# A cross-network tower on one core: the replicated fields loaded through two DMA queues

## The edit

ScalarE gets a function that loads the upper 64 partitions of a group of tiles of `x0_rep` on its own DMA queue. It is called at five places of each chunk, behind casts of layer 2 (groups 2, 4 and 6, for k = 3, 4 and the next chunk's k = 0) and of layer 1 (group 0, for the next chunk's k = 1 and 2). SyncE keeps the loads of the lower 64 partitions, and all loads of the first section. In the group k = 4, whose last tile has one field in both halves, that tile is loaded by one transfer over all 128 partitions; before, its lower half was part of the four-tile load and its upper half a transfer of its own.

```diff
--- before.py
+++ after.py
@@ -279,7 +279,7 @@
         h1_ready, h2_ready, y_ready = sem("h1_ready"), sem("h2_ready"), sem("y_ready")
         y_stored = sem("y_stored")
 
-        waited, pool_waited = sem("waited"), sem("pool_waited")
+        waited, pool_waited, act_waited = sem("waited"), sem("pool_waited"), sem("act_waited")
 
         N_CONSTS, N_WEIGHTS, TURNS = 11, 5, 2
         STORES, FIRST_STORES = 2, 3
@@ -292,6 +292,20 @@
         def gathered_in(r, n):
 
             return 16 * FIELDS * n if r == 1 else FIRST_ROWS + 16 * FIELDS * (n - 1)
+
+        def fields_from(chunk, field, outer, inner, n=1):
+
+            base = x0_dram[bass.ds(chunk, 1), 1 + field:2 + field, :]
+            return bass.AP(base.tensor, base.offset, [[outer[0] * COLS, outer[1]],
+                                                      [inner[0] * COLS, inner[1]], [1, n * COLS]])
+
+        def tiles_to(tensor, rows, at, n):
+            return tensor[rows, at:at + n, :].rearrange("p t c -> p (t c)")
+
+        def used(section, j, rel, tiles):
+
+            groups = section.find(2, rel).groups
+            return Counts(section, j).groups + max(g.n for g in groups if set(g.tiles) & set(tiles)) + 1
 
         block = ctx.enter_context(nc.Block())
 
@@ -314,15 +328,6 @@
                 sp.wait_ge(gathered[r], before)
                 sp.sem_inc(waited, 1)
                 sp.dma_start(ids_sb[:, r, :], ids[bass.ds(b * ROWS, ROWS), :]).then_inc(ids_loaded[r], 16)
-
-            def fields_from(chunk, field, outer, inner, n=1):
-
-                base = x0_dram[bass.ds(chunk, 1), 1 + field:2 + field, :]
-                return bass.AP(base.tensor, base.offset, [[outer[0] * COLS, outer[1]],
-                                                          [inner[0] * COLS, inner[1]], [1, n * COLS]])
-
-            def tiles_to(tensor, rows, at, n):
-                return tensor[rows, at:at + n, :].rearrange("p t c -> p (t c)")
 
             def store_x0(b):
                 sp.wait_ge(turned_taken, TURNS * (b + 1))
@@ -382,19 +387,13 @@
                     sp.sem_inc(waited, 1)
                 c = Counts(section, j).chunk + rel
                 at, loaded = x_slot(rel, 4 * k), x0_loaded[rel % 2][k]
-                sp.dma_start(tiles_to(x0_rep, slice(0, KEPT), at, 4),
-                             fields_from(c, 4 * k, (0, KEPT), (0, 1), 4)).then_inc(loaded, 16)
                 n = 3 if k == 4 else 4
-                sp.dma_start(tiles_to(x0_rep, slice(KEPT, 128), at, n),
-                             fields_from(c, TILES + 4 * k, (0, KEPT), (0, 1), n)).then_inc(loaded, 16)
+                for half in (0, 1) if section is FIRST else (0,):
+                    sp.dma_start(tiles_to(x0_rep, slice(KEPT * half, KEPT * (half + 1)), at, n),
+                                 fields_from(c, TILES * half + 4 * k, (0, KEPT), (0, 1), n)).then_inc(loaded, 16)
                 if k == 4:
-                    sp.dma_start(x0_rep[KEPT:128, at + 3, :],
-                                 fields_from(c, SHORT_K, (0, KEPT), (0, 1))).then_inc(loaded, 16)
-
-            def used(section, j, rel, tiles):
-
-                groups = section.find(2, rel).groups
-                return Counts(section, j).groups + max(g.n for g in groups if set(g.tiles) & set(tiles)) + 1
+                    sp.dma_start(x0_rep[:, at + 3, :],
+                                 fields_from(c, SHORT_K, (0, 2), (0, KEPT))).then_inc(loaded, 16)
 
             for dst, src in ((eye_sb[:], eye), (bias_sb[:, 0:1], bias0), (bias_sb[:, 1:2], bias1),
                              (bias_sb[:, 2:3], bias2), (row0_sb[:], row0)):
@@ -683,6 +682,21 @@
                 act.wait_ge(y_ready, t + 1)
                 act.dma_start(out_rows[bass.ds(t, 1), :], y_sb).then_inc(y_stored, 16)
 
+            def load_upper_x0(section, j, rel, k, before):
+
+                act.wait_ge(prod_ready, before)
+                act.sem_inc(act_waited, 1)
+                if k == 0 and rel % PER_BLOCK == 0:
+                    act.wait_ge(x0_stored, stored(2 * j + rel // PER_BLOCK))
+                    act.sem_inc(act_waited, 1)
+                at, n = x_slot(rel, 4 * k), 3 if k == 4 else 4
+                act.dma_start(tiles_to(x0_rep, slice(KEPT, 128), at, n),
+                              fields_from(Counts(section, j).chunk + rel, TILES + 4 * k, (0, KEPT), (0, 1), n)
+                              ).then_inc(x0_loaded[rel % 2][k], 16)
+
+
+            own_after, next_after = {(2, 2): 3, (2, 4): 4}, {(2, 6): (0,), (1, 0): (1, 2)}
+
             def section_scalar(section, j):
                 before = Counts(section, j)
                 for p in section.phases:
@@ -702,6 +716,15 @@
                             hi, slot = 2 * hi_slot(section, g), 2 * p_slot(section, g)
                             src = own_prod[:] if g.kind == OWN else prod[:, slot:slot + 2, :]
                             nc.scalar.copy(prod_hi[:, hi:hi + 2, :], src).then_inc(hi_ready, 1)
+                        rel = p.chunk + 1 if p.layer == 2 else p.chunk
+                        if section is LOOP or section is LAST and p is not section.phases[-1]:
+                            if (p.layer, g.i) in own_after:
+                                k = own_after[p.layer, g.i]
+                                load_upper_x0(section, j, rel, k, used(section, j, rel - 1, range(4 * k - 12, 4 * k - 8)))
+                            if not (section is LAST and rel == STEPS - 1):
+                                for k in next_after.get((p.layer, g.i), ()):
+                                    load_upper_x0(section, j, rel + 1, k,
+                                                  used(section, j, rel - 1, range(8 + 4 * k, 12 + 4 * k)))
                         if p.layer == 2 and g.i == 2 and prev.layer == 0:
                             take(section, j, prev)
                         if p.layer == 1 and g.i == 4 and prev.layer == 2:
```

## What the kernel has to compute

```python
e = stack([tbl_f[ids[:, f]] for f in range(39)], axis=1)      # (2048, 39, 16) = x0
xk = e
for W, b in ((w0, b0), (w1, b1), (w2, b2)):                   # W: (39, fields of xk, 128)
    z = relu(einsum('bhd,bkd,hks->bsd', e, xk, W) + b[None, :, None])
    if not last: xk, keep = z[:, :64], z[:, 64:]              # 64 go on, 64 are kept
    else:        keep = z
    direct.append(keep)
z = sum(concatenate(direct, axis=1), axis=-1)                 # (2048, 256)
h = relu(concatenate([z, dense_ctx], axis=1) @ W_top1 + b_top1)
y = relu(h @ W_top2 + b_top2) @ W_top3
```

## Baseline

| what | value |
|---|---|
| time, median of 3 (lowest to highest) | 2580.03 us (2567.26 to 2588.22) |
| the profiled execution: its own time / its span | 2578.11 us / 2576.3 us |
| TensorE matmuls busy | 2431.9 us (94%) |
| VectorE busy | 2069.6 us (80%) |
| GpSimd busy | 1934.3 us (75%) |
| ScalarE busy | 1214.4 us (47%) |
| moved by DMA, all queues | 507.19 MB, mean 197 GB/s |
| SyncE's DMA queue, time of its packets | 87.3% of 16 engines' span |
| chain that ended last, by what it runs through | GpSimd 28%, TensorE 28%, issue 22%, DMA 14% |
| of that chain: DMA into `shifts` from `x0_dram` | 9% |

### One profiled run, no edit

The page is one execution under the profiler, slowest core; times in us unless marked ns, Lnnn a source line. Parts: engine busy times, 40 slices in busy tenths (PEclk is TensorE's granted clock), DMA queues, the critical chain, the costliest instruction groups (busy, mean ns, idle before and its releaser), DMA issues.

```text
span 2576.3 us, 30984 instructions
## 1 busy us (share of the span) xinstructions
PE 2431.9 (94%) x7772; PEld 1449.2 (56%) x7772; DVE 2069.6 (80%) x1994; ACT 1214.4 (47%) x1426; POOL 1934.3 (75%) x1208
## 2 busy tenths in 40 slices
PE   3899999999999999999999999999999999899998
PEld 1455555655555555555555555655556556566564
DVE  3788886888868988788887988888986988878884
ACT  1254554445444555444544454454544545445452
POOL 7587786888868878787877877877886878765553
PEclk9999999999999999999999999999999999999999
DMA  7999997999979999899998999979998899979990
GB/s 202 213 206 198 209 210 166 215 201 205 206 163 214 212 208 208 182 206 209 215 215 176 207 197 207 215 174 212 210 211 195 201 197 210 201 168 214 201 206 11
DMA packets 136193, 507.19 MB, mean 197 GB/s; under 512 B 31157, under 2 KB 49053, under 8 KB 90669
## 3 DMA queue, kind: packets, MB, share of 16 engines
q1 hardware_dynamic: 115965, 499.61, 87.3%
q0 software_dynamic: 20000, 5.16, 1.9%
q10 hardware_dynamic: 16, 0.01, 0.0%
HBM read 496.85 MB, written 7.82 MB: 196 GB/s over the span
## 4 chain that ended last, share of the span: by engine, by line
POOL 28%; PE 28%; issue 22%; DMA 14%; SPq 4%; DVE 3%; ACT 1%; POOLq 0%; DVEq 0%; ACTq 0%
POOL prod_lo L469 16%; PE acc L819 14%; POOL emb L452 12%; DMA shifts<-x_dram 9%; DMA x_dram<-h 4%; PE acc L843 4%; PE acc L827 3%; PE acc L829 3%; DVE prod L601 3%; SPq L372 2%; PE spare L777 1%; ACT prod_hi L704 1%; PE spare L775 1%; SPq L388 0%; SPq L385 0%
## 5 line engine op out<-in xcount | busy, mean ns | idle before, releaser
L469 POOL TENSOR_TENSOR prod_lo<-prod,prod_hi 128x1024 fp32r<-128x1024 f32 x562 | 1332.2, 2386 | 459.6 <-ACT prod_hi L704 454.9
L601 DVE TENSOR_TENSOR prod<-x,x_rep 128x1024 f32<-128x1024 f32 x1152 | 1334.8, 1216 | 154.5 <-PE acc L843 73.1
L819 PE MATMUL acc<-prod,w_whole 128*128 128x512 f32 x2944 | 1402.1, 597 | 0.3
L704 ACT CAST prod_hi<-prod 128x1024 fp32r<-128x1024 f32 x562 | 588.8, 1048 | 764.6 <-DVE prod L601 637.0
L819 PEld LDWEIGHTS acc<-prod,w_whole 128*128 128x128 f32 x2944 | 559.2, 191 | 422.1 <-issue 349.8
L843 PE MATMUL acc<-prod_lo,w_hi 128*128 128x512 f32 x1316 | 641.2, 556 | 35.4 <-POOL prod_lo L469 35.4
L827 PE MATMUL acc<-prod_hi,w_hi 128*128 128x512 f32 x1316 | 596.8, 454 | 71.4 <-ACT prod_hi L704 71.1
L452 POOL DMA_INDIRECT emb<-table,ids_sb x585 | 558.0, 954 | 137.7 <-issue 117.2
L829 PE MATMUL acc<-prod_hi,w_lo 128*128 128x512 f32 x1316 | 522.5, 397 | 0.0
L843 PEld LDWEIGHTS acc<-prod_lo,w_hi 128*128 128x128 f32 x1316 | 246.8, 191 | 293.1 <-issue 210.4
L601 DVE TENSOR_TENSOR prod<-x,shifts 128x1024 f32<-128x1024 f32 (+1 forms) x192 | 194.9, 1043 | 229.5 <-DMA shifts<-x_dram 195.4
(11 more groups left out here) (49 smaller groups left out, 663.9 us busy)
## 6 DMA issues: line engine op xcount, KB each, us to landing
x_rep<-x_dram SPq DMA_DIRECT2D x576, 512.0 KB, 19.2
shifts<-x_dram SPq DMA_DIRECT2D x64, 1280.0 KB
x_rep<-x_dram SPq DMA_DIRECT2D x64, 384.0 KB
own_last_sb<-x_dram SPq DMA_DIRECT2D x64, 256.0 KB
shifts<-x_dram SPq DMA_DIRECT2D x64, 256.0 KB
shifts<-x_dram SPq DMA_DIRECT2D x256, 64.0 KB
own_sb<-x_dram SPq DMA_DIRECT2D x64, 256.0 KB
emb<-table,ids_sb POOLq DMA_INDIRECT x585
```

Source lines behind the costliest of these rows:

```text
L469: nc.gpsimd.tensor_tensor(prod_lo[:, p:p + 2, :], prod[:, p:p + 2, :], prod_hi[:, hi:hi + 2, :].bitcast(f32), ALU.subtract).then_inc(pool_ ...
L601: nc.vector.tensor_tensor(to, x.unsqueeze(1).to_broadcast([128, n, COLS]), operand, ALU.mult).then_inc(prod_ready, 1)
L704: nc.scalar.copy(prod_hi[:, hi:hi + 2, :], src).then_inc(hi_ready, 1)
L819: last = nc.tensor.matmul(z, w_whole[:, k, :], prod[:, ring + i, :], start=first and i == 0, stop=final and i == len(g.tiles) - 1)
```

## Timing with the edit

The kernel now needs 37.5% more time.

The changed kernel takes 3541.66 us (median of 4 runs, 3530.02 to 3550.37), the kernel before 2573.65 us beside it (median of 4, the three runs of the table above and one more). The ratio is 1.3754, with a 95% interval of 1.3662 to 1.3847. The profiled execution has a span of 3547.8 us against 2576.3.

What follows compares the result with a forecast made beforehand. The prediction took transfers to bound the kernel where the change acts; 2580 us, minus 130 of VectorE's wait, plus 20 for ScalarE's issues and 30 for TensorE, gave 2500 us, range 2410 to 2640.

Steps and rivals of the forecast that it cites:

- the sum: Whole kernel: 2580 us, minus 130 for VectorE's wait, plus 20 for ScalarE's issues, plus 30 for TensorE, gives 2500 us.
- The step from two queues that fill both halves at once to a rate from 207 towards 270 GB/s: Replicated loads, 5.1 MB per chunk: 24.6 us would become 18.9 at best; half counted on, 2.9 us per chunk.
- the lower of two rates seen before: Transfers through most of a chunk: about 207 GB/s, taken as due to replicated loads going to 64 partitions at a time.
- the 130 us credited: VectorE's wait for layer 0's fields: 130 of its 212 us were expected to go.
- 53 waits, read as 53 chunks: VectorE at layer 0's fields: idle for 212.2 us, said to be in 53 of 64 chunks.
- The way to slower named in the prediction: Next chunk's upper halves (1.5 MB) delay layer 0's fields 2 us per chunk at 207 GB/s: about 2700 us.
- The kernel is bound by its transfers where the change acts: Where the change acts, transfers were said to bound the kernel, with transfer engines over 90% busy in most slices.
- layer 0's fields are what is waited for: VectorE was said to idle 212.2 us for these fields, against 7.9 us for the replicated tiles.
- ScalarE's five issues per chunk, charged at 20 us: On ScalarE, 47% busy: five issues at 0.49 us, 2.5 us per chunk, delay some casts, adding 20 us.
- The 30 us charged for TensorE: TensorE, 94% busy, was expected to take back about 30 us of the gain.

## Looking back

### Why the prediction was wrong

**The main cause, which had no term in the sum.** The prediction did not mention the one-field tile's single transfer, and so took it as costing nothing. Its source repeats one row as 2 times 64, and that puts 128 packets of 2 KB on two transfer engines. In the changed kernel VectorE waited 608 us for the replicated tiles, 605 of them before the product that reads that tile, against 8 us before; and in a chunk looked at closely, 0.12 of the 16 engines, two, were busy when layer 0's last field landed. With nothing changed but the source to 16 times 8, the kernel took 2960.55 us instead of 3541.66: 581 of the 968 us lost (3541.66 against 2573.65); with 4 times 32 it took 3131.08. The two engines hold up not only their own tile. SyncE's next issues, of 64 KB each, went from 0.65 us to 1.39 in the median and up to 9.56, and layer 0's fields, queued behind, came late as well: VectorE's wait for them rose from 212 to 598 us. These two waits account for the whole loss.

The Trainium skill states the rule, on the page "DMA: Bandwidth & Descriptors", section "Why a DMA increments its semaphore by 16 and not by 1": a transfer runs on the largest number of engines, up to 16, that divides the slowest dimension (of size above one) of both sides. The trace agrees with it: two engines for 2 times 64 against 128 partitions. The time falls with the count too, 3541.66 us with 2, 3131.08 with 4 and 2960.55 with 16.

**The step from two queues that fill both halves at once to a rate from 207 towards 270 GB/s failed.** It took the lower of two rates seen before for the price of filling 64 partitions at a time. With the transfer on 16 engines, loads of the lower 64 partitions from one queue and of the upper 64 from the other, at once, moved 220 GB/s, loads of the upper 64 alone 212, and the kernel before, with the two in turn, 222. Both queues beside layer 0's fields moved 197 in the stretch looked at. The lower rate was not due to one half being filled at a time, so there was next to nothing to gain, and the 130 us credited never came: the wait that they were to shorten, 212 us, grew. (Its 53 waits, read as 53 chunks, are 45 before one product and 8 before another.) What the higher rate of the 1280 KB load is due to is not shown.

The Trainium skill's page "DMA: Bandwidth & Descriptors", section "Issuing engines are not separate DMA queues", says that transfers run on the same 16 engines whichever engine starts them; the two queues' shares of 52% and 45% in that stretch and the 197 GB/s agree.

**The way to slower named in the prediction was right in kind and too small.** It was that the rate stays at 207 GB/s and the next chunk's upper halves (the loads of partitions 64 to 127, now on ScalarE's queue) hold up layer 0's fields by 2 us per chunk, for 2700 us. With the transfer on 16 engines, issuing those halves behind layer 0's fields took the time from 2960.55 to 2742.33 us: 218 us, 3.4 us per chunk, instead of some 130.

**What it did not see in the split.** With the upper halves out of SyncE's queue, its lower halves stand in a row, beside the last of layer 0's fields. Sorted that way for the next chunk's loads in one queue, with no second one and the one-field transfer on 16 engines, the kernel took 2755.82 us against 2562.71 with lower and upper in turn: 193 us. In that stretch the engines were busy and moved 154 GB/s; with the upper halves in a row, 205, and the kernel took 2635.85 us. Why lower halves in a row are slow beside those fields is not shown.

The steps add up to the result: 2563 us with one queue and the one-field tile by one transfer on 16 engines, 2756 with the lower halves in a row, 2742 with the upper halves on a second queue behind layer 0's fields, 2961 with these issued early, 3542 with the two engines. They are not independent: the two engines cost 581 us with early upper halves, 223 us with late ones, and 338 us (2901 against 2563) in one queue with halves in turn.

**What held.** The kernel is bound by its transfers where the change acts, and layer 0's fields are what is waited for: that is why everything that delayed them showed in full. ScalarE's five issues per chunk, charged at 20 us, cost nothing that can be told apart: an issue took 0.48 us in the median, ScalarE's busy time is 1210.6 us against 1214.4, and the two-queue kernel with late upper halves (2742.33 us) is no slower than its one-queue counterpart (2755.82). The 30 us charged for TensorE were not tested by any run.

### What to carry to other kernels

Before a repeated row is written as an outer and an inner count, look at the outer count: with 2, two engines carried a transfer that sixteen could, and 16 times 8 instead of 2 times 64, with bytes, queues and number of transfers alike, was worth 581 us here. Where one queue's order is the order in which the data is needed, a second queue takes that order away: issue there only what is needed later than all that is still queued elsewhere. A busy share of the transfer engines far below one while an engine waits for a transfer (0.12 here) can mean that a few engines carry it, and not that bandwidth is free. Other transfers of the same kernel may have the same fault: the four 64 KB loads have an outer count of 4, and about four engines were busy alone before the change too.

### What the runs showed of the hardware that was not expected

A DMA issue can block for long: four issues of 64 KB loads took 10.45 us in one chunk, and with the transfer in front of them on 16 engines instead of two 0.66 us each in the median. Loads into the lower 64 partitions in a row, beside loads of layer 0's fields, moved 154 GB/s, and loads into the upper 64 at the same point 205, with the engines equally busy; why is not shown. Loads into both halves at once, from two queues, moved hardly more than loads into one half (220 against 212 GB/s), and no more than both in turn from one queue (222).
